# The passage from attention to feed-forward: first steps on VectorE, a later second layer, four transfer buffers, another order of weight fetches

**Trace summary.** How to read it: one execution, slowest core, us unless ns; L and a number is a source line. 1 busy time by engine, 2 the same in 40 slices (tenths; PEclk the granted TensorE clock), 3 DMA queues, 4 the chain that set the end, 5 groups by cost and what they waited for, 6 DMA issues and landing times.

```text
span 1439.5 us, 36833 instructions; the slowest of 8 cores (1432.1 to 1439.5 us)
## 1 busy us (share of the span) xinstructions
PE 1365.3 (95%) x11200; PEld 767.5 (53%) x11296; DVE 1156.2 (80%) x1373; ACT 1112.0 (77%) x1814; POOL 216.3 (15%) x404
## 2 busy tenths in 40 slices
PE   1899999999999999999999999979999999999996
PEld 1666445565666666666666666534444444444443
DVE  4586757799999999999999996199898888888851
ACT  4687328899899999999999999887777777777700
POOL 4233100111111011111101110022210000000011
PEclk9999999999999999999999999989999999999999
DMA  9864400135254342443202220167867667666674
GB/s 232 216 168 89 81 1 17 28 52 94 43 101 86 58 98 57 78 87 71 58 2 50 65 75 25 24 199 215 241 204 194 191 185 201 185 193 195 168 227 141
DMA packets 85047, 168.91 MB, mean 117 GB/s; under 512 B 29520, under 2 KB 33520, under 8 KB 84080
## 3 DMA queue, kind: packets, MB, share of 16 engines
q1 hardware_dynamic: 66448, 105.61, 26.8%
q0 software_dynamic: 18416, 60.96, 18.6%
HBM read 154.30 MB, written 35.65 MB: 132 GB/s over the span
## 4 chain that ended last, share of the span: by engine, by line
PE 86%; issue 4%; DVE 3%; DMA 3%; ACT 3%; POOL 0%; DVEq 0%; ACTq 0%; POOLq 0%
PE ps L1094 17%; PE ps L1172 17%; PE ps L1276 14%; PE ps L1242 13%; PE ps L1223 10%; PE ps L1081 5%; PE ps L1074 3%; DMA xts<-xt 2%; PE ps L1057 2%; PE ps L1049 2%; PE ps L1260 1%; PE ps L1113 1%; PE ps L1176 1%; PE ps L1097 1%; DVE g L1600 1%
## 5 line engine op out<-in xcount | busy, mean ns | idle before, releaser
L1374 ACT ACTIVATE et<-ps 128x512 bf16<-128x512 f32 x1088 | 580.6, 600 | 40.7 <-PE ps L1094 19.4
L1501 DVE TENSOR_REDUCE mx<-ps 128x1 f32<-128x1024 f32 x448 | 528.1, 1217 | 58.3 <-PE ps L1172 52.0
L1094 PE MATMUL ps<-qh,ka 115*128 115x512 bf16 (+3 forms) x1280 | 385.7, 347 | 1.3 <-issue 0.6
L1172 PE MATMUL ps<-ka,qh 112*128 112x512 bf16 (+1 forms) x1152 | 327.3, 367 | 4.1 <-issue 1.9
L1223 PEld LDWEIGHTS ps<-va,et 128*128 128x128 bf16 x4352 | 211.0, 97 | 107.3 <-issue 17.2
L1223 PE MATMUL ps<-va,et 128*128 128x65 bf16 x4352 | 241.4, 193 | 2.5 <-ACT et L1374 0.4
L1242 PE MATMUL ps<-xnTq,wq_sb 128*128 128x512 bf16 x998 | 241.2, 380 | 1.4
L1094 PEld LDWEIGHTS ps<-qh,ka 115*128 115x128 bf16 x1280 | 120.7, 97 | 79.4 <-issue 8.7
L1242 PEld LDWEIGHTS ps<-xnTq,wq_sb 128*128 128x128 bf16 x1024 | 99.3, 98 | 118.1 <-issue 2.5
L1401 ACT ACTIVATE t<-ps,b1t 128x512 f32<-128x512 f32 x122 | 82.4, 679 | 91.5 <-PE ps L1242 91.5
L1427 ACT ACTIVATE g<-t,biases 128x1024 f32<-128x1024 f32 x128 | 145.5, 1137 | 4.9 <-DVE hq L1615 4.4
(11 more groups left out here) (116 smaller groups left out, 1503.6 us busy)
## 6 DMA issues: line engine op xcount, KB each, us to landing
wq_sb<-w1bf SPq DMA_DIRECT2D x128, 256.0 KB, 4.0
w2c<-w2bf SPq DMA_DIRECT2D x128, 256.0 KB, 3.7
xtile<-xb SPq DMA_DIRECT2D x24, 512.0 KB, 7.2
w1bf<-w POOLq DMA_DIRECT2D x8, 1024.0 KB, 10.2
w2bf<-w POOLq DMA_DIRECT2D x8, 1024.0 KB, 9.9
xts<-xt POOLq DMA_DIRECT2D x32, 256.0 KB, 5.1
rsd<-os POOLq DMA_DIRECT2D x32, 256.0 KB, 4.0
rl<-rsd POOLq DMA_DIRECT2D x32, 256.0 KB, 5.2
```

The source lines that it names most:

```text
L1094: ins = e.matmul(bank[:, at:at + w], KA[h % 4][0:115, kt * 128:(kt + 1) * 128], QH[h % 3][0:115, q0:q0 + w], start=True, stop=not own)
L1172: ins = e.matmul(bank[:, m:m + wd], QH[hd % 3][0:112, oi * 128:(oi + 1) * 128], KA[hd % 4][0:112, at + m - pos:at + m - pos + wd], start=T ...
L1374: e.activation(weights(U)[:, 0:w], bank[:, 0:w], AF.Exp, scale=SCALE96).then_inc(s_taken, 1)
L1501: return e.reduce_max(MX[:, row_of(oi), at:at + 1], bank, axis=AX.X)
```

**Starting point.**

| what | before |
|---|---|
| median of 3 runs | 1447.15 us (1447.15, 1582.88, 1445.45) |
| profiled execution | 1441.01 us, span of the slowest core 1439.5 us |
| spans of the 8 cores | 1432.1 to 1439.5 us |
| TensorE (PE) busy | 1365.3 us, 95% of the span |
| VectorE (DVE), ScalarE (ACT) busy | 1156.2 us (80%), 1112.0 us (77%) |
| one ScalarE pass over 128x1024 (L1427) | 1137 ns |
| VectorE pass over 128x1024 (L1588) | 1218 ns |
| from issue to landing, `wq_sb<-w1bf` (first-layer weights, SyncE) | median 4.0 us |
| from issue to landing, `xts<-xt` (x, GpSimd) | median 5.1 us |

**Computes.**

```python
# x: (4, 4096, 1024); 16 heads, 64 + 32 (rotary) columns per head; feed-forward width 4096
xn = layernorm(x)
q = concat([heads(xn @ Wq, 64), rope(heads(xn @ Wqr, 32))])
latent = xn @ Wkvd                       # (..., 256)
k = concat([heads(latent @ Wku, 64), rope(xn @ Wkr)])
v = heads(latent @ Wvu, 64)
scores = where(causal, q @ k.T / sqrt(96), -inf)
m = max(scores); e = exp(scores - m)
attn = (e / (sum(e) + exp(lobo_log))) @ v
attn = attn @ Wo

h = xn @ w1 + b1
h = round(h * 256) / 256                 # float2fix
h = interp(h, 33 points of exact GELU on [-4, 4])   # 0 below, identity above
h = round(h * 256) / 256
ffn = round((h @ w2 + b2) * 256) / 256
out = x + attn + ffn
```

**Change tried.** Names in the diff: `s_...` are semaphores. Steps 0 and 1 of the chain behind the first layer (segment and offset) are done by VectorE during the last head, right behind its evictions; VectorE's six evictions add `ROUND` in the same instruction, so that steps 0 to 2 need no rounding pass on ScalarE. On TensorE `heads_out` and `second` stand six (before: four) tiles behind `hidden`, and the loop begins with hidden tile 10 where it began with two more `heads_out`. The buffers for x, for the re-read sums and for the results are four each (before: two), and `XT` lies at another address. SyncE fetches the remaining first-layer weights and the second-layer weights in the order of TensorE's loop, and it stores the last two output tiles, which GpSimd did before. VectorE's `residual` pairs come in steps 1, 2, 4, 5, ... (before: 1, 2, 3, 5, 6, ...) and `total` one step later. The declarations of semaphores are left out.

```diff
@@ -643,11 +644,11 @@
         G1 = sb(f, "g1", [128, 2, 1024], F32)
         W2C = sb(f, "w2c", [128, 6, 8, 128], BF16)
         HQ0 = sb(f, "hq0", [128, 32, 512], BF16)
-        sb(f, "under_w1c", [128, 13000], BF16)
-        XT = sb(f, "xts", [128, 2, 512], F32)
-        RL = sb(f, "rl", [128, 2, 512], F32)
+        XT = sb(f, "xts", [128, 4, 512], F32)
         OT = sb(f, "ot", [128, 512], F32)
-        OS = sb(f, "os", [128, 2, 512], F32)
+        sb(f, "under_w1c", [128, 7280], BF16)
+        RL = sb(f, "rl", [128, 4, 512], F32)
+        OS = sb(f, "os", [128, 4, 512], F32)
     KA = [KA01[:, 0, :], KA01[:, 1, :], KA23[:, 0, :], KA23[:, 1, :]]
     QH = [QH01[:, 0, :], QH01[:, 1, :], QH2[:]]
     VA, YT = [VA0[:], VA1[:]], [YT0[:], YT1[:]]
@@ -827,14 +828,19 @@
             e.dma_start(out=W2C[:, n % 6, :, :].rearrange("p a b -> p (a b)"),
                         in_=w2bf[j * 128:(j + 1) * 128, :]).then_inc(s_w2[n % 6], 16)
 
-        for fc in range(HIDDEN, 32):
-            load_w1(0, fc)
-        e.wait_ge(s_pv, len(UNITS))
-        for tg in range(1, 5):
-            for j in range(32):
-                if tg < 4:
-                    load_w1(tg, j)
-                load_w2(tg - 1, j)
+        for n in range(HIDDEN, 128 + 38):
+            if n < 128:
+                load_w1(n // 32, n % 32)
+            if n == 38:
+                e.wait_ge(s_pv, len(UNITS))
+            if n >= 38:
+                load_w2((n - 38) // 32, (n - 38) % 32)
+        for n in range(30, 32):
+            blk, ft = n // 8, n % 8
+            e.wait_ge(s_oev, 32 + n + 1)
+            e.dma_start(out=outd[ft * 128:(ft + 1) * 128, blk * 512:(blk + 1) * 512],
+                        in_=OS[:, n % 4, :]).then_inc(s_last, 16)
+        e.wait_ge(s_last, 32)
 
 
     def pool_program(e):
@@ -1012,35 +1018,35 @@
 
         def load_xt(n):
             blk, ft = n // 8, n % 8
-            e.dma_start(out=XT[:, n % 2, :], in_=xtd[ft * 128:(ft + 1) * 128,
+            e.dma_start(out=XT[:, n % 4, :], in_=xtd[ft * 128:(ft + 1) * 128,
                                                      blk * 512:(blk + 1) * 512]
-                        ).then_inc(s_xt[n % 2], 16)
+                        ).then_inc(s_xt[n % 4], 16)
 
         def load_rs(n):
-            e.dma_start(out=RL[:, n % 2, :], in_=rsd[n * 128:(n + 1) * 128, :]
-                        ).then_inc(s_rl[n % 2], 16)
-
-        load_xt(0)
-        load_xt(1)
+            e.dma_start(out=RL[:, n % 4, :], in_=rsd[n * 128:(n + 1) * 128, :]
+                        ).then_inc(s_rl[n % 4], 16)
+
+        for n in range(4):
+            load_xt(n)
         for n in range(32):
             e.wait_ge(s_oev, n + 1)
-            e.dma_start(out=rsd[n * 128:(n + 1) * 128, :], in_=OS[:, n % 2, :]
-                        ).then_inc(s_rs[n % 2], 16)
-            if n + 2 < 32:
-                load_xt(n + 2)
-        for i in range(2):
-            e.wait_ge(s_rs[i], 256)
-        load_rs(0)
-        load_rs(1)
-        for n in range(32):
+            e.dma_start(out=rsd[n * 128:(n + 1) * 128, :], in_=OS[:, n % 4, :]
+                        ).then_inc(s_rs[n % 4], 16)
+            if n + 4 < 32:
+                load_xt(n + 4)
+        for i in range(4):
+            e.wait_ge(s_rs[i], 128)
+        for n in range(4):
+            load_rs(n)
+        for n in range(30):
             blk, ft = n // 8, n % 8
             e.wait_ge(s_oev, 32 + n + 1)
             e.dma_start(out=outd[ft * 128:(ft + 1) * 128, blk * 512:(blk + 1) * 512],
-                        in_=OS[:, n % 2, :]).then_inc(s_os[n % 2], 16)
-            if n + 2 < 32:
-                load_rs(n + 2)
-        for i in range(2):
-            e.wait_ge(s_os[i], 256)
+                        in_=OS[:, n % 4, :]).then_inc(s_os[n % 4], 16)
+            if n + 4 < 32:
+                load_rs(n + 4)
+        for i in range(4):
+            e.wait_ge(s_os[i], 16 * len(range(i, 30, 4)))
 
 
     def pe_program(e):
@@ -1292,15 +1298,13 @@
             heads_out(n, range(7))
         for n in range(4):
             heads_out(n, range(7, 8))
-        for n in range(4, HIDDEN - 4):
-            heads_out(n)
-        for n in range(HIDDEN, 164):
+        for n in range(HIDDEN, 166):
             if n < 128:
                 hidden(n // 32, n % 32)
-            if n < 36:
-                heads_out(n - 4)
-            else:
-                second((n - 36) // 32, (n - 36) % 32)
+            if n < 38:
+                heads_out(n - 6)
+            else:
+                second((n - 38) // 32, (n - 38) % 32)
 
 
     def act_program(e):
@@ -1408,9 +1412,10 @@
                          ).then_inc(s_rnd, 1)
 
         def segment(k):
-            e.wait_ge(s_rnd, k + 1)
-            if k == 0:
-                e.wait_ge(s_pass, AT_PASS["key", 7, 7] + 1)
+            if k == 2:
+                e.wait_ge(s_f, 6)
+            else:
+                e.wait_ge(s_rnd, k - 2)
             if k >= 2:
                 e.wait_ge(s_g, 2 * k - 2)
                 e.wait_ge(s_v3, k - 1)
@@ -1432,11 +1437,11 @@
                 evacuate(k)
             if k >= 1:
                 gelu(k - 1, 0)
-            if k < 64:
+            if 3 <= k < 64:
                 rounded(k)
             if k >= 1:
                 gelu(k - 1, 1)
-            if k < 64:
+            if 2 <= k < 64:
                 segment(k)
 
 
@@ -1540,7 +1545,15 @@
             e.tensor_scalar(RY[:, n % 2, :, 0:1], YS[:, n % 2, :, 64:65],
                             c_tile[:, n // 4:n // 4 + 1], None, ALU.add).then_inc(s_den, 1)
 
+        def offset(k):
+
+            e.wait_ge(s_seg, k + 1)
+            a = T1[:, k % 3, :]
+            e.scalar_tensor_tensor(a, T2[:, k % 2, :], ROUND - SEG, a, ALU.add, ALU.subtract
+                                   ).then_inc(s_v3, 1)
+
         def evacuate(n):
+
 
             if n == 0:
                 e.wait_ge(s_cst, 80)
@@ -1551,7 +1564,15 @@
             e.wait_ge(s_hmm, n + 1)
             e.tensor_scalar(T1[:, n // 2, 512 * (n % 2):512 * (n % 2) + 512],
                             PS[:, 2048 + (n % 4) * 512:2048 + (n % 4) * 512 + 512],
-                            b1t[:, n:n + 1], None, ALU.add).then_inc(s_f, 1)
+                            b1t[:, n:n + 1], ROUND, ALU.add, ALU.add).then_inc(s_f, 1)
+            if n in (1, 3):
+                k = n // 2
+                if k == 0:
+                    e.wait_ge(s_pass, AT_PASS["key", 7, 7] + 1)
+                e.wait_ge(s_f, n + 1)
+                e.tensor_scalar(T2[:, k, :], T1[:, k, :], SEG - ROUND, None, ALU.add
+                                ).then_inc(s_seg, 1)
+                offset(k)
 
         def inverse(n):
             e.wait_ge(s_den, n + 1)
@@ -1581,13 +1602,6 @@
             else:
                 take(q[1])
 
-        def offset(k):
-
-            e.wait_ge(s_seg, k + 1)
-            a = T1[:, k % 3, :]
-            e.scalar_tensor_tensor(a, T2[:, k % 2, :], ROUND - SEG, a, ALU.add, ALU.subtract
-                                   ).then_inc(s_v3, 1)
-
         def interpolate(k, part):
             tg, fp = k // 16, k % 16
             a, g0, g1 = T1[:, k % 3, :], G0[:, k % 2, :], G1[:, k % 2, :]
@@ -1618,42 +1632,43 @@
 
         def residual(n):
             e.wait_ge(s_out, n + 1)
-            e.wait_ge(s_xt[n % 2], 16 * (n // 2 + 1))
-            if n >= 2:
-                e.wait_ge(s_rs[n % 2], 16 * (n // 2))
+            e.wait_ge(s_xt[n % 4], 16 * (n // 4 + 1))
+            if n >= 4:
+                e.wait_ge(s_rs[n % 4], 16 * (n // 4))
             bank = PS[:, (n % 4) * 512:(n % 4) * 512 + 512]
-            e.tensor_tensor(OS[:, n % 2, :], bank, XT[:, n % 2, :], ALU.add).then_inc(s_oev, 1)
+            e.tensor_tensor(OS[:, n % 4, :], bank, XT[:, n % 4, :], ALU.add).then_inc(s_oev, 1)
 
         def total(n):
             m = 32 + n
             e.wait_ge(s_oa, 4 * n + 4)
-            e.wait_ge(s_rl[n % 2], 16 * (n // 2 + 1))
+            e.wait_ge(s_rl[n % 4], 16 * (n // 4 + 1))
             bank = PS[:, (m % 4) * 512:(m % 4) * 512 + 512]
             ft = n % 8
-            if n >= 2:
-                e.wait_ge(s_os[n % 2], 16 * (n // 2))
-            else:
-                e.wait_ge(s_rs[n % 2], 256)
+            if n >= 4:
+                e.wait_ge(s_os[n % 4], 16 * (n // 4))
+            else:
+                e.wait_ge(s_rs[n % 4], 128)
             e.wait_ge(s_oev, m)
             after(e.tensor_scalar(OT[:], bank, b2t[:, ft:ft + 1], ROUND, ALU.add, ALU.add))
-            e.scalar_tensor_tensor(OS[:, n % 2, :], OT[:], -ROUND, RL[:, n % 2, :],
+            e.scalar_tensor_tensor(OS[:, n % 4, :], OT[:], -ROUND, RL[:, n % 4, :],
                                    ALU.add, ALU.add).then_inc(s_oev, 1)
 
         for k in range(64):
             if k >= 1:
                 interpolate(k - 1, 0)
-            offset(k)
+            if k >= 2:
+                offset(k)
             if k >= 1:
                 interpolate(k - 1, 1)
```

(13 more changed lines are left out.)

**Estimate beforehand.** TensorE was taken to bound the feed-forward part, leaving gains only in the passage and the tail: 5.5 + 3 + 1 + 1 = 10.5 us off a level near 1446 us gave 1435.5 us, range 1429 to 1442 us.

**Outcome.** The edit saved 1.2% of the run time.

| what | before | after |
|---|---|---|
| runs that the ratio rests on | 1445.45, 1447.15 us | 1423.74, 1427.43, 1429.90 us |
| ratio after / before | | 0.9877, 95% interval 0.9856 to 0.9898 |
| profiled execution | 1441.01 us | 1429.90 us |
| mean span of the 8 cores | 1435.7 us | 1421.3 us |

The kernel is 1.2% faster, about 17.8 us (14.8 to 20.8); 10.5 us had been predicted. Three further runs, two before (1582.88 and 1600.93 us) and one after (1611.53 us), were 9 to 13% longer, the last with a granted clock of 0.84 to 0.86 on one die, and are not used.

What follows compares the result with a forecast made beforehand.

Steps and rivals of the forecast that it cites:

- the passage: Way out of the last head, 930 to 1036 us: said to lose some 15.5 us, of which 9.5 us were forecast back.
- the tail: End of the kernel, TensorE idle for the last 10.5 us: SyncE issuing the last two stores was given 1 us.
- The long stall: TensorE's 4.81 us wait for VectorE's residual addition: with its slow matmuls to shrink to about 1 us, gain 5 to 6.
- the small stalls: TensorE's short waits for VectorE's residual addition in the feed-forward start: four buffers were to remove 3 us of them.
- The first stall: TensorE's wait before about 941 us: mostly stays, for hidden tile 10's weights, ending near 940.5 instead of 941.3 us, gain 1.
- the collision of the x and weight fetches: Strongest counter-case: four x loads and six weight fetches meet at 937 us, an 8 us wait follows, then about 1452 us.
- the steady part: Feed-forward from 1048 to 1424 us: TensorE busy 373.34 of 376 us at full clock, so nothing to win.
- count of the loss: Slow matmuls out of the last head: 16 in 5.30 us and 8 in 3.57 us, counted as about 3.5 us more.

**Why the prediction fell short: right on the passage in sum only, wrong on the tail.**

The direction was right and the size too small: 10.5 us were forecast, and by the ratio 17.8 us (14.8 to 20.8) came. Per core the traces show 16.3 us, in two parts. The passage out of the last head gave 9.95 us (498.8 to 488.85 us from the first matmul of the output projection to VectorE's last result, mean of eight cores): TensorE no longer waits for VectorE's residual additions, which free its output banks. The tail behind it gave 6.4 us (8.87 to 2.50 us): GpSimd's closing DRAIN no longer stands behind the last store.

**The step that failed is the tail.** The prediction saw that TensorE is idle in the last 10.5 us and that SyncE instead of GpSimd stores the last two tiles, and gave that 1 us, as if only the issue and the transfer changed hands. The cause is another: at the end of its program GpSimd runs a DRAIN of 5.6 us (5617 ns, from 1433.6 us), which started only once its last store had landed, and the end of all engines waited for it. In the changed kernel GpSimd's last store is an earlier tile, its DRAIN (5944 ns) runs from 1415.7 us on, under TensorE's last matmuls, and behind SyncE's last store only 0.2 us follow. With the last two stores alone put back on GpSimd the tail was 9.35 us again, with a DRAIN of 6.1 us behind the last landing, and the rest of the stretch unchanged (488.7 us). Issue and landing together are worth the remaining 0.8 us, about what the prediction gave; the DRAIN is what it left out. Per core the sum is 5.8 us short (10.5 against 16.3), and 5.4 of them are this term. The closing instructions were there to be read: a chain of waits ends with the last busy instruction, at 1431.7 us, and 7.8 us of the span lie behind it.

The Trainium skill, "DMA: Bandwidth & Descriptors", Latency and other measured facts, gives about 0.6 us to the first byte for a transfer issued by SyncE and about 1 us for one issued by GpSimd. By these figures the move is worth an estimated 0.4 us. The landings here differ the same way, by 0.3 us (2.1 us on SyncE, 2.4 us on GpSimd); it isn't what the 6.4 us are made of.

**The passage was right in its sum, 9.5 us forecast and 9.95 measured,** but not in its terms, and that the sum agrees so well is partly luck: one term was 1.5 us too high, another about 1 us too high, a third about 1 us too low, and a wait of 0.8 us was not seen.

- The long stall (3.7 to 5.7 us near 965 us, waiting for VectorE's residual addition) and the slow matmuls behind it were to shrink to about 1 us, a gain of 5 to 6 us. They went: the stall was 4.8 us in the mean of the cores, and after the change one core alone still waits there, for 0.7 us. The slow matmuls come on top, 1.7 us on the slowest core before (3.57 us for eight in place of 1.89); over the whole stretch TensorE's work at 1.2 GHz fell from 8.1 to 3.9 us, worth an estimated 2.1 us. The stall comes with the lag of four groups, over a step in which VectorE adds no residual (a lag of four without such a step was not run): with the lag alone put back to four it returned on all eight cores, 4.81 us on seven, though VectorE did not wait for x at that point, and with the lag of six alone in the kernel before it was gone. With four buffers alone it stayed, 2.5 to 3.85 us.
- Four buffers for x, the sums and the results were given 3 us, the small stalls at 1024 to 1036 us of core 4; in the mean of the cores the small stalls were 2.2 us. Alone the buffers are worth 3.6 us (498.8 to 495.2 us), as the long stall gets shorter too. But in the changed kernel their removal costs 7.5 us (488.85 to 496.4 us): VectorE then waits 14 to 23 us for x, falls behind, and TensorE waits for it in many small pieces, 6.6 us in the mean. The small stalls of the kernel before were no measure of what the x waits can cost. One reading is that its long stall gave VectorE time to catch up; that was not tested.
- The first stall (before 950 us) was to become 0.8 us shorter and grew instead, from 3.85 to 4.3 us in the mean of the cores. The prediction named the right wait, for tile 10's weights, and took 4.0 us for their fetch, the median of the whole run. It was 5.2 us on core 0, in a window in which the DMA engines were 97% busy; on the eight cores it was 2.7 to 5.7 us, 4.2 us in the mean, and 3.4 us in the mean with two buffers, where two fetches of x go beside it and not four. So the collision of the x and weight fetches, by which the prediction allowed for a first stall of 8 us, was real, but cost 1 us or less. On core 7 the stall is longer for another reason: TensorE first waits 3.7 us for the transposed output of the last head. As forecast, one group of slow matmuls stayed: 3.46 us for eight on core 0, where later groups take 1.89 us, at a granted clock of 0.53, behind 4.6 us without work.
- The early steps (segment and offset of steps 0 and 1, done by VectorE in the last head) did what was said: ScalarE, without five of its passes, evicted first 6.1 us behind the first matmul of the output projection, before 11.9 us, and VectorE's first residual addition came 1.5 us earlier, where 2 us had been estimated. They are worth 1.6 us: with them alone put back on ScalarE the stretch took 490.45 us. Their place is the first stall. The new order of TensorE takes hidden tile 10 first, and that waits for ScalarE's eviction of tile 6, up to 5.8 us when the lag alone was changed and the early steps left on ScalarE.
- That the steady part has nothing to give was nearly right. TensorE is busy 370.00 of 370 us from 1048 to 1418 us on the slowest core after the change. But the 373.34 of 376 us before held a wait of 0.76 us, there on all eight cores between 1371 and 1379 us, for VectorE's last result of the first layer. The lag of six removed it; with the lag put back to four it was 1.95 us.

The prediction's count of the loss was a little high as well: 16 matmuls in 5.30 us and 8 in 3.57 us, against 1.89 us for 8, are 3.2 us too long and not 3.5, so the passage lost 15.1 us. The forecast does not hang on it.

**The parts need each other.** Undone one at a time, buffers, lag and early steps cost 7.5, 5.9 and 1.6 us, 15.0 together; the passage gained 9.95. Done alone, buffers and lag give 3.6 and 4.1 us, 7.7 together; the early steps alone were not run. Each removes a lateness of VectorE or ScalarE that would still reach TensorE without it: with the lag of six alone VectorE still waited 11.0 to 15.8 us for x, and with four buffers alone the long stall was left.

Not separated are the moved empty step of the residual and the order of the weight fetches as such. Before, TensorE waited for feed-forward weights only once in the stretch, 0.37 us on one core; after, beside the first stall, 0.7 to 0.8 us on two cores. What the new order of fetches adds or costs by itself is open. Open too is whether the early steps delay the end of the last head: the four kernels that have them reach the output projection at 928.0 to 930.0 us in the mean, the four without at 927.4 to 928.8 us, in one trace each.

**What to carry to other kernels.**

When the last transfer of a kernel is issued by GpSimd, look at the closing instructions of each queue and at the time between the last busy instruction and the end of the span: here a DRAIN of 5.6 us stood there and was hidden by giving the last two of 64 stores to SyncE. When TensorE waits in turn for several helpers, a stall read from the profile is worth what the next limit leaves of it: do each part alone and undo each part alone, since the two differ (3.6 and 7.5 us for the same buffers). And give the first fetch of a burst a range: the median of the whole run was 4.0 us, and this fetch took 2.7 to 5.7 us on the eight cores.

**What was not expected of the hardware.**

GpSimd's closing DRAIN has a length of its own: 5617 ns in the kernel before and with the lag of six alone, 5454 ns with two buffers in the changed kernel, 5944 ns in the changed kernel, 6107 ns in both kernels with four buffers and all stores on GpSimd. Each length is the same on all eight cores. It does not need the other engines to be done: 5944 ns were taken while TensorE still worked. SyncE's, behind the last store, took 7 ns. Two stores less on GpSimd go with 163 ns less in both pairs (6107 and 5944 ns, 5617 and 5454 ns). What sets its length was not tested; the kernels with four buffers have two more semaphores each for four kinds of transfer, and the tail of those that end on GpSimd is 0.5 us longer (9.35 and 9.33 us against 8.87 and 8.89 us).
